# Layer 1 differential attention: row-grouped float32 scores instead of stacked bf16 parts, column-grouped values, and the retention's K and V projected in the FFN pass

### What is the reference?

```python
def _L1_attn_ref(x, Wq, Wk, Wv, Wo, lq1, lk1, lq2, lk2):     # x is layernormed
    H, hd = 8, 16
    q = (x @ Wq.T).reshape(B, S, 2 * H, hd).transpose(0, 2, 1, 3) * hd ** -0.5
    k = (x @ Wk.T).reshape(B, S, 2 * H, hd).transpose(0, 2, 1, 3)
    v = (x @ Wv.T).reshape(B, S, H, 2 * hd).transpose(0, 2, 1, 3)
    attn = softmax(q @ k^T + causal)                           # 16 score heads
    w = attn[:, :, 0] - lam * attn[:, :, 1]                    # pairs of heads
    o = w @ v
    o = o * rsqrt(mean(o * o) + EPS) * (1.0 - LAMBDA_INIT)
    return o @ Wo.T
def _L1_xattn_ref(query, key, value, Wq, Wk, Wv):              # retention, key = value = ctx
    q, k, v = query @ Wq, key @ Wk, value @ Wv
    return (xpos(q) @ xpos(k)^T * decay) @ v
...
x = x + _L1_attn_ref(_layernorm(x), ...)
x = x + _L1_xattn_ref(_layernorm(x), ctx, ctx, ...)
x = x + _L1_ffn_ref(_layernorm(x), ...)                        # fp4 quantised weights
```

### Which lines change?

The stacks, the three bf16 parts and their DRAM round trip go. Q and K stay float32; K is kept twice, once with the odd and once with the even heads' rows zeroed, so that each group of 32 rows of the array works on one of two heads. The row pass is 12 rounds over four banks each, and it is finished before the second pass begins. In the second pass each of 4 units (u) handles 4 heads; values and denominators go to four groups of 32 columns; results are turned by VectorE's 32x32 transpose. The projections of the retention's K and V move into the last four batches of layer 0's FFN pass. The steps of the weight quantisation are spread among VectorE's new work.

```diff
-        part = sb("d_part", [P, 3, KT, 2 * S], BF16)
-        qs = sb("d_qs", [ROWS + 2, H1, S], BF16)
-        ks = sb("d_ks", [ROWS + 2, H1, S], BF16)
+        qt = sb("d_qt", [P, KT, S])
+        kpad = sb("d_kpad", [P, KT, 2, S])
...
-        @block.sync
-        def _(sp):
-            for f in range(KT):
-                sp.wait_ge(part3, 2 * f + 2)
-                sp.dma_start(parts_dram[:, P * f:P * (f + 1), :].rearrange("c p n -> p c n"), part[:, :, f, :])\
-                  .then_inc(parts_out[f], 16)
-                sp.wait_ge(parts_out[f], 16)
-                for c in range(NCOMBO):
...
@@ own_batch, tensor @@
+            def row_round(n):
+                f, t, es = ROUNDS[n]
+                if n >= 2:
+                    pe.wait_ge(max_done, n - 1)
...
+                for r in range(4):
+                    pe.matmul(quad[:, r, :, :], qt[group(r), f, P * t:P * (t + 1)], kpad[group(r), f, e, 0:nk],
+                              start=True, stop=False, skip_group_check=True)
+                for r in range(4):
+                    last = pe.matmul(quad[:, r, :, nk - P:nk], ident16[:, :], causal_qk[:, :].unsqueeze(1).broadcast_to([P, len(es), P]),
+                                     start=False, stop=True, skip_group_check=True)
+                last.then_inc(rows_done, 1)
...
+            def weigh(u, kts, bank):
+                f, s = divmod(u, 2)
+                for kt in kts:
+                    pe.wait_ge(masked, TT * u + (1, 2, 4, 3)[kt])
+                    c, n = PV_AT[kt], S - P * kt
+                    for r in range(4):
+                        head = 4 * f + r
+                        w = ones[:, 0:DV1] if bank == DEN else v[:, kt, DV1 * head:DV1 * (head + 1)]
+                        last = pe.matmul(pb[bank][group(r), P * kt:S], w, pt[:, u % PT_RING, r, c:c + n], start=kt == 0, stop=kt == 2,
+                                         skip_group_check=True)
+                return last
...
+            for n in range(2 * NR):
+                row_round(n)
...
@@ own_batch, vector @@
+            pad_keys(0)
+            pad_keys(1)
...
+            weight_front(0, range(1, 7))
+            turn_den(0)
+            turn_num(0)
             weight_back(0)
-            maxima(0)
-            maxima(1)
-            weight_front(1)
-            weight_back(1)
-            combine(0)
+            weight_front(1, range(3))
+            turn_den(1)
+            turn_num(1)
+            weight_front(1, range(3, 6))
+            square_sums(0)
+            turn_den(2)
+            rms_norm(0)
+            turn_num(2)
+            weight_front(1, range(6, 7))
+            weight_back(1)
+            turn_den(3)
+            turn_num(3)
             square_sums(1)
             rms_norm(1)
             weight_front(2)
...
@@ FFN pass of layer 0, tensor @@
+                def project_ctx(j):
+                    if j:
+                        pe.wait_ge(ctx_copied.sem, j)
+                    else:
+                        pe.wait_ge(g["own_in"], OWN_LOADS)
...
                         if i == TURN_AFTER and not last:
                             turn_x(b + 1)
+                        if i == 1 and b >= early:
+                            project_ctx(b - early)
```

More of the change, by code:

```diff
@@ L1375, in _ @@
                 pool.wait_ge(h_padded.sem, 1)
+                for n in range(2):
+                    pool.memset(g["f_raw"][n][FR[-1]:P, (FT - 1) * D:FT * D], 1.0).then_inc(h_padded.sem, 1)
+                    pool.wait_ge(h_padded.sem, n + 2)
                 scale_x(0, first=True)
@@ L1448, in turn_x @@
                     done.then_inc(turned.sem, 1)
+                def project_ctx(j):
[3 more added lines that the diff above has]
+                        pe.wait_ge(g["own_in"], OWN_LOADS)
+                    for k in range(KT):
+                        if j < KT:
+                            done = pe.matmul(pb[1][:, :], g["r_wk"][:, k, P * j:P * (j + 1)], ctx_t[:, k, :], start=k == 0, stop=k == KT - 1)
+                            continue
+                        for t in range(2):
+                            c = P * (2 * (j - KT) + t)
+                            done = pe.matmul(pb[1][:, D * t:D * (t + 1)], ctx_t[:, k, c:c + P], g["r_wv"][:, k, :],
+                                             start=k == 0 and t == 0, stop=k == KT - 1, skip_group_check=True)
+                    done.then_inc(ctx_done.sem, 1)
                 def turn(b, first=False, last=False):
@@ L1682, in own_batch @@
 def own_batch(nc, ins, out, g):
-    x, ident, ident16, half, pb, parts_dram = (g[k] for k in ("own", "ident", "ident16", "half", "banks", "parts_dram"))
+    x, ident, ident16, half, ones, ps, pb = (g[k] for k in ("own", "ident", "ident16", "half", "ones", "psum", "banks"))
     with Stage(nc) as ctx:
@@ L1709, in own_batch @@
[L1709 to L1723, removed]
@@ new lines, in own_batch @@
+        ntop_t = [sb(f"d_ntop_t{f}", [P, S], BF16) for f in range(KT)]
+        pt = sb("d_pt", [P, PT_RING, 4, 2 * S + S // 2])
+        dt = sb("d_dt", [P, S // 32, 32])
+        rden = sb("d_rden", [P, S // 32])
+        nt = sb("d_nt", [P, 2, S // 32, 32])
+        o = sb("d_o", [P, KT, S // 32, 32])
+        sq = sb("d_sq", [P, KT, S // 32, 32])
+        ms = sb("d_ms", [P, KT, S // 32])
+        rms = sb("d_rms", [P, KT, S // 32])
+        ot = sb("d_ot", [P, KT, S])
+        kept, rq = pt[:, 1, :, 0:S], qt
@@ L1756, in own_batch @@
[L1756 to L1763, removed]
+        q_done, qt_done, k_done, kpad_done, v_done, v_copied = \
+            (sem("d_" + n) for n in ("q_done", "qt_done", "k_done", "kpad_done", "v_done", "v_copied"))
@@ L1769, in own_batch @@
-        project_banks = (0, 1, 2, 5)
+        w_step, w_turned, w_copied = sem("f_w_step"), sem("f_w_turned"), sem("f_w_copied")
+        ROUNDS = [(f, t, es) for f in range(KT) for t, es in ROW_ROUNDS]
+        NR = len(ROW_ROUNDS)
+        NSTEP = len(T_STEPS)
+        NU = 2 * KT
+        NUM, DEN = 6, 7
+        x_banks = (0, 3)
+        q_banks, k_banks, v_bank = (2, 4), (3, 5), 6
         score_at = ((0, 0), (1, 0), (2, 0), (1, S - P))
         sum_at = ((0, 0), (0, D), (2, 0), (2, D))
-        turned_at = ((5, 7, 0), (6, 7, D))
@@ L1844, in _, with mask, rms_root @@
-            pool.wait_ge(masked, NU)
+            def mask(j):
+                slot = pt[:, (j // NSTEP) % PT_RING, :, :]
+                pool.wait_ge(pt_done, 2 * j + 2)
+                for kt, c in T_STEPS[j % NSTEP]:
+                    p = slot[:, :, PV_AT[kt]:PV_AT[kt] + P]
+                    pool.affine_select(out=p, in_=p, pattern=[[0, 4], [1, P]], compare_op=ALU.is_ge, fill=0.0, base=0,
+                                       channel_multiplier=-1).then_inc(masked, 1)
+            def rms_root(f):
+                pool.wait_ge(ms_done, f + 1)
+                pool.tensor_scalar(ms[:, f, :], ms[:, f, :], 1.0 / DV1, EPS, ALU.mult, ALU.add).then_inc(ms_eps, 1)
+                pool.wait_ge(ms_eps, f + 1)
+                pool.tensor_tensor(rms[:, f, :], ms[:, f, :], half[:, 0:S // 32], ALU.pow).then_inc(rms_done, 1)
+                pool.wait_ge(rms_done, f + 1)
@@ L1845, in _ @@
+            pool.memset(ntop[:, :, :, :, :], 0.0).then_inc(ntop_set, 1)
+            pool.wait_ge(ntop_set, 1)
+            root(0)
+            rotate(0)
+            for j in range(NU * NSTEP):
+                mask(j)
+            pool.wait_ge(masked, NU * TT)
             rms_root(0)
@@ L1921, in _ @@
+            exponentials(1)
+            exponentials(2)
+            copy_ntop(1)
+            for j in range(NSTEP, NU * NSTEP):
+                exponentials(j)
+                if j == 3 * NSTEP + 1:
                     square(0)
-            copy_nd(1, (2, 1), NU)
+            copy_weight(0)
             square(1)
-            copy_weight(0)
-            for f in range(KT):
-                act.wait_ge(o_turned, f + 1)
-                act.activation(ot[:, f, :], pb[3 + f][:, :], ACT.Copy).then_inc(ot_done, 1)
@@ L2021, in turn_nd, with scores @@
-            def turn_nd(n, k, bank, done):
-                for t in range(TT):
-                    last = pe.transpose(pb[bank][:, P * t:P * (t + 1)], nd[:, n, k, P * t:P * (t + 1)], ident[:, :])
-                last.then_inc(done, 1)
-            def turn_outputs(n):
-                pe.wait_ge(nd_done, 3 * n + 3)
-                turn_nd(n, 2, 3, den_turned)
-                turn_nd(n, 0, 4, num_turned)
-                pe.wait_ge(rden_done, n + 1)
-                turn_nd(n, 1, 3, num_turned)
+            def scores(j):
+                u, n = divmod(j, NSTEP)
+                f, s = divmod(u, 2)
+                if n == 0 and s == 0:
+                    pe.wait_ge(ntop_copied, f + 1)
+                if j == 1:
+                    pe.wait_ge(max_done, 2 * NR)
+                if j >= 1:
+                    pe.wait_ge(pt_done, 2 * j - 1)
+                for kt, c in T_STEPS[n]:
+                    for r in range(4):
```

(95 more changed lines are left out.)

401 lines of the change are left out of this document (129 added, 272 removed).

### What did one profiled run look like?

One profiled execution on the slowest core, in us unless ns is written; L12 is line 12 of the kernel. 1 busy time (PEld: TensorE's weight loads), 2 busy tenths in 40 slices (PEclk: granted clock), 3 DMA queues, 4 the chain that ended last, 5 costly groups with the idle time before them and its releaser, 6 DMA issues. The chain is left out here.

```text
span 730.0 us, 9313 instructions; the slowest of 8 cores (726.8 to 730.0 us)
## 1 busy us (share of the span) xinstructions
PE 563.3 (77%) x3356; PEld 295.5 (40%) x3356; DVE 487.8 (67%) x990; ACT 252.9 (35%) x422; POOL 255.5 (35%) x265
## 2 busy tenths in 40 slices
PE   4596989898699899997762777748378999665695
PEld 4343454545346364644341332324222333533363
DVE  2504665895977959696987688877863570653572
ACT  0102535252152525353421677732202344120121
POOL 0200326244080716171822677616001263210351
PEclk9787999998899989998885799868856999589698
DMA  7510200103020101010000741000690000000000
GB/s 213 158 61 31 69 1 19 70 1 127 0 87 1 59 1 59 3 57 2 1 0 17 208 140 30 0 1 1 115 138 8 1 2 0 1 0 0 1 0 30
DMA packets 19781, 31.28 MB, mean 43 GB/s; under 512 B 4293, under 2 KB 12942, under 8 KB 19606
## 3 DMA queue, kind: packets, MB, share of 16 engines
q1 hardware_dynamic: 19734, 30.68, 16.0%
HBM read 28.00 MB, written 2.90 MB: 42 GB/s over the span
## 5 line engine op out<-in xcount | busy, mean ns | idle before, releaser
L445 POOL TENSOR_SCALAR_AFFINE_SELECT pt<-pt 128x1024 f32<-128x1024 f32 x64 | 70.8, 1129 | 164.8 <-ACT pt L529 164.8
L529 ACT ACTIVATE pt<-psum 128x1024 f32<-128x1024 f32 x64 | 62.0, 1021 | 57.0 <-PE psum L686 57.0
L896 DVE TENSOR_REDUCE top<-psum 128x8 f32<-128x264 f32 (+1 forms) x64 | 50.3, 827 | 44.2 <-PE psum L659 44.0
L622 PE MATMUL psum<-wckv,xt 128*128 128x512 f32 x128 | 69.3, 680 | 0.8 <-ACT xt L501 0.8
L1842 POOL TENSOR_SCALAR_AFFINE_SELECT d_pt<-d_pt 128x128 f32<-128x128 f32 (+1 forms) x48 | 23.1, 487 | 87.1 <-ACT d_pt L1915 87.0
L708 PE MATMUL psum<-pt,v 128*32 128x512 f32 x256 | 36.7, 647 | 14.2 <-POOL pt L445 11.3
L622 PEld LDWEIGHTS psum<-wckv,xt 128*128 128x128 f32 x128 | 38.1, 314 | 22.0 <-issue 13.1
L2161 DVE TENSOR_REDUCE d_top<-psum 128x1 f32<-128x384 f32 (+3 forms) x44 | 27.4, 641 | 26.3 <-PE psum L1978 25.7
L2015 PE MATMUL psum<-d_pt,d_v 128*32 128x512 f32 (+3 forms) x128 | 44.2, 455 | 0.9 <-ACT d_nd L1872 0.5
L1365 POOL TENSOR_TENSOR h<-up,gate 128x512 f32<-128x512 f32 x32 | 41.0, 1301 | 9.9 <-ACT up L1495 9.3
L2017 PE MATMUL psum<-d_pt,pick 128*32 128x512 f32 (+3 forms) x128 | 44.2, 456 | 0.0
(11 more groups left out here) (346 smaller groups left out, 1189.7 us busy)
## 6 DMA issues: line engine op xcount, KB each, us to landing
xin<-in_x SPq DMA_DIRECT2D x8, 512.0 KB, 6.7
ctx_t<-in_ctx_t SPq DMA_DIRECT2D x8, 512.0 KB, 5.1
xres<-in_x_mirrored SPq DMA_DIRECT2D x8, 512.0 KB, 4.1
parts_dram<-d_part SPq DMA_DIRECT2D x2, 768.0 KB, 7.1
d_qs<-parts_dram SPq DMA_DIRECT2D x12, 128.0 KB, 6.4
d_ks<-parts_dram SPq DMA_DIRECT2D x12, 128.0 KB, 7.0
rot<-in_rot SPq DMA_DIRECT2D x1, 1024.0 KB, 12.3
raw_weight<-in_l0f_down SPq DMA_DIRECT2D x1, 704.0 KB, 7.9
```

Of the source, the lines that this page charges most:

```text
L445: pool.affine_select(out=p, in_=p, pattern=[[0, 2], [1, S]], compare_op=ALU.is_ge, fill=0.0, base=1, channel_multiplier=-CF).then_inc(mask ...
L529: act.activation(pt[:, n % 2, 2 * i:2 * i + 2, :], quad[:, 2 * i:2 * i + 2, :], ACT.Exp, scale=D ** -0.5)\
L622: last = pe.matmul(KV[:, :], xt[:, k, i:i + CF * (NC - 1) + 1:CF], wckv[:, i, k, :], start=i == 0 and k == 0, stop=i == CF - 1 and k == KT ...
L896: last = dve.tensor_reduce(top[:, t, :, 2 * f:2 * f + 2], quad[:, :, OFF[t]:OFF[t] + 2 * nk].rearrange("p r (e k) -> p r e k", e=2), AX.X, ...
```

### What were the times without the change?

| what | value |
|---|---|
| three timed runs | 773.76, 754.72, 730.95 us (median 754.72) |
| the profiled execution's time | 731.76 us |
| its span on the slowest core | 730.0 us (cores 726.8 to 730.0) |
| mean granted TensorE clock of the cores | 0.858 to 0.865 |
| PE busy | 563.3 us, 77% |
| DVE busy | 487.8 us, 67% |
| ACT busy | 252.9 us, 35% |
| POOL busy | 255.5 us, 35% |
| DMA | 31.28 MB, 19781 packets |

### What happened to the run time?

Change in run time: -5.6%.

The kernel after takes 690.82 us (median of 9 runs, 690.19 to 734.31) against 731.89 us (median of 10 runs of the kernel before, 730.4 to 773.76). The ratio is 0.9443, with a 95% interval of 0.9433 to 0.9454: 41 us or 5.6% less. A program on eight cores has executions in which some cores are granted a lower clock; the ratio leaves them out, and they are why the three runs shown before the prediction had a median of 754.72.

What follows compares the result with a forecast made beforehand. VectorE was to bound both passes over the scores; 14 + 25 + 35 + 7, about 81 us against 138, less 4 us charged to the FFN pass, took the profiled 732 to about 679; predicted 685 us, range 665 to 712.

Steps and rivals of the forecast that it cites:

- The front: Start of the changed stage, before the scores: normalisation, transposes, projections and key padding, predicted at some 14 us.
- The row pass: First pass over the scores, finding each row's maximum: predicted about 25 us, bounded by VectorE.
- The second pass: Pass computing scores, exponentials, values and denominators: predicted 35 us bound by VectorE, with TensorE's matmuls and max correction about 22.
- The close: End of the changed stage, behind the second pass: predicted at some 7 us.
- The FFN pass: Pass ahead of the changed stage, taking on the retention projections: charged 4 us more.
- The way to the other side: Grouped float32 matmuls at half clock don't overlap, both score passes come to 70 us: about 755 us; chance of slower 0.02.
- The DRAM round trip: Front of the old stage: TensorE nearly idles 17 us while DMA is 97% busy with the stacks; the trip goes.

### Why was the prediction right about the time and wrong about what bounds the second pass?

The prediction said 685 us with a range of 665 to 712, and a profiled kernel of about 679. The median is 690.82, and the profiled execution took 691.36 us with a span of 689.6. The stage was to shrink from 138 to 81 us, by 57; to the normalised output it shrank by 42.2, to 95.6. That the median came within 6 us of 685 is in part luck: 6 us had been added to the 679 for repeats that would run longer than the profiled execution, and the median lies no higher than it. Without them the forecast was some 12 us short, and 15 in the stage. Term by term, up to the turned output (96.4 us):

**The front (normalisation, transposes, projections, key padding), 14 us predicted, 16.4 measured.** Right but for 2.4 us. No split into parts, no DRAM trip, no projections of the retention. Its first 7.3 us run at clock 0.50.

**The row pass, 25 us on VectorE, 25.6 measured** (511.46 to 537.1). Right in size and cause: in its main part VectorE is busy 22.0 of 23.2 us, nearly all of it reading maxima, at about the rate taken from the kernel before.

**The second pass, 35 us bound by VectorE, with 22 us of TensorE work.** This is the step that failed: TensorE bounded the pass, and it took 41 us. The prediction took 0.15 us for 512 columns from the groups of layer 0, dividing busy time by the number of instructions on the page. But a float32 matmul stands there as two instructions: 128 are shown for the 64 that the program issues. The true price is about 0.25 to 0.30 us per 512 columns (12.0 us of scores and 20.1 us of values and denominators, 40 and 80 such). With the corrections by the maxima, 4.3 us, TensorE had 36.4 us of the work that was priced at 22, and the projection of V, 3.7 us, came on top. So TensorE bounded the pass: busy 32.6 of 35.4 us in its main part, with VectorE at 25.9. From the end of the row pass to the last numerator matmul it took 41.1 us (537.1 to 578.2).

**The close, 7 us predicted, 13.2 measured** (578.2 to 591.4). In the main it follows from the same error. VectorE waits for TensorE and for GpSimd's roots, most of 16.3 us between 537 and 591, and the weight steps that stand behind these waits in its program spill into the close. With VectorE's program reordered alone, the new kernel gained only 2.5 us in the stage (688.26 us), as new holes opened before other results of TensorE.

**The FFN pass, 4 us predicted, 2.5 measured.** Right in kind, 1.5 us too high. The pass itself grew by 1.6 us (67.5 to 69.1), and two memsets of the weights' padding, 0.74 us, came before it. With the retention's projections moved back alone, the new kernel took 692.59 us: nothing gained or lost beyond 2 us.

**The way to the other side,** grouped matmuls at half clock that don't overlap, 755 us, did not happen: four overlap, and the clock is 1.00 in both passes. It named the right lever, though: without most of the overlap of values and denominators the new kernel took 715.62 us (next paragraph).

**The main cause of the 41 us is that four value or denominator matmuls, on four groups of 32 columns, now run side by side instead of two, in a pass that TensorE bounds.** Both kinds together cover 20.1 us of TensorE instead of 44.2. The prediction counted this work at about half its new price and never set it against the old one, where the largest saving lay that a run could separate. With only the order of these matmuls changed in the new kernel, so that most neighbours share a group and TensorE spends 47.0 us on them, the kernel took 715.62 us instead of 690.82: 24.8 us of the 41 lost by order alone. Scaled to the 24.1 us that the change removed, it is about 22, and about 19 if 3.8 us of waits for exponentials, which the new order added, are left out first. With two groups at a time in part of the batches the stage grew by 2.9 us for 6.5 us put back on TensorE, and with one at a time in nearly the same batches by 9.6 for 13.9, so some 4 us are hidden and the rest counts nearly in full. That the 24.1 us come mostly from four groups in place of two is read from the timelines (0.44 ns a column in pairs, 0.24 in fours, which makes 36 us against 20); no run put the old pairs back. The Trainium skill says of the array (TensorE: Matmul & The Clock Gate, Part 3: Packing small matmuls — row/col tiling) that small matmuls with different tile positions run concurrently in it, and it gives a 2.38-fold speed for three tiles of 32 columns. The trace agrees in kind: a batch of twelve took 1.50 us with four groups in turn and 3.51 us with the three of each group one after another, 2.3-fold for four.

**The DRAM round trip, which the prediction put first, was worth 7 us alone in the kernel before, and not the 17 us in which TensorE nearly idled.** TensorE did sit idle 15.1 us for it, with DMA 97% busy. But VectorE quantised a weight in that time, 12 us of work. With the trip taken out alone (the stacks read from a constant array), the kernel before fell to 724.74 us, 7.0 less in the span, and TensorE waited 10 us for VectorE instead. With the weight moved behind the maxima as well, the maxima ended 17 us earlier but the kernel gained only 9.6 us in the span, as the weight then stood before the first combine.

What remains, some 10 to 15 us beside the 19 to 22 and the 7, was not separated by a run. Three things in it are seen in the timelines: the way to the first transpose, 11.4 us before and 4.7 after, by a shorter norm (below) and the moved projections, against 2.5 us more ahead of the stage; the bf16 splits that went with the stacks; and the clock, as the first half of the row pass took 16.9 us at clock 0.50 in the kernel before, and in the kernel after the whole pass takes 25.6, 12.8 for a half, at 1.00.

These shares need not add up. The order of the matmuls was taken back in the new kernel, and the trip was taken out of the old one. In the new kernel, whose weight steps are spread over the second pass, the trip might cost more than 7 us: the way to the first row matmul, with the trip, the splits and the first weight in it before, is 24.2 us shorter. No run put the trip back there.

### What carries over to other kernels?

Order float32 matmuls with 32 output columns so that four neighbours in the program write four column groups. In a pass that TensorE bounds, the order of a loop alone was worth 25 us here. Before pricing work from a group on the page, divide by the matmuls that the program issues and not by the recorded instructions. And before counting a wait as gain, see what other engine works under it: a 15 us wait for DMA gave 7 us when it alone was removed, since VectorE's program had 12 us of work there that has to go somewhere.

### What the hardware did that was not expected

**VectorE's norm stood still during a small memset on GpSimd.** In the kernel before, the four operations that normalise x took 8.21 us as one stretch; in the kernel after the same four took 1.38. The lines of the kernel before, then of the kernel after:

```profile
495.73 8.21 DVE L2137 TENSOR_SCALAR o_xh<-x,o_mv,o_rstd 128x256 f32<-128x256 f32 x4 [1.47 <-POOL o_rstd L1812]
...
496.52 6.96 POOL L1833 MEMSET d_ks<- 2x8192 bf16 x1
```

```profile
498.28 1.38 DVE L2100 TENSOR_SCALAR o_xh<-x,o_mv,o_rstd 128x256 f32<-128x256 f32 x4 [1.55 <-POOL o_rstd L1807]
```

One of the four took 7.09 us, and the shortest 0.39. The stretch ends 0.5 us after the memset. The memset fills two rows of the stack and is gone with them. The Trainium skill names such a case (SBUF — State Buffer, Summary: rules for kernel authors): when VectorE is in its two-port mode and GpSimd works as well, the one that issues second blocks until the other is done. The lengths agree with it (6.96 and 1.38 make 8.34), but no run shows the mode that VectorE was in, and the memset was not taken out by itself.

**TensorE was faster with more work ahead.** With the retention's projections, 9 us, put back at the start of the layer 1 stage, the Q projection behind them took 1.99 us instead of 3.78. The granted clock was 1.00 there; in the new kernel it was 0.50 up to this projection, behind a stretch in which TensorE was busy 1.97 of 7.3 us. The way to the first row matmul grew by 1.1 us only.
